# Mode multiplication of a Fourier tower as three fp16 products of high and low parts

**Profile.** The page is one execution under the profiler, slowest core; times in us unless marked ns, Lnnn a source line. Parts: engine busy times, 40 slices in busy tenths (PEclk is TensorE's granted clock), DMA queues, the critical chain, the costliest instruction groups (busy, mean ns, idle before and its releaser), DMA issues.

```text
span 254.1 us, 8787 instructions; the slowest of 8 cores (252.0 to 254.1 us)
## 1 busy us (share of the span) xinstructions
PE 239.3 (94%) x3871; PEld 160.9 (63%) x3871; DVE 152.8 (60%) x381; ACT 119.1 (47%) x243; POOL 100.5 (40%) x100
## 2 busy tenths in 40 slices
PE   8998999999999999999999999999999879999791
PEld 4688855557987465779745657987453545574461
DVE  6151548753533976462469763543886766877784
ACT  2153348753534787363358853533785411732140
POOL 6000073640392066008033640399996132352322
PEclk9997999999999999999999999999999897999998
DMA  3960008991171000000820000000000000000000
GB/s 67 258 212 3 3 1 250 233 374 69 55 279 48 3 3 0 6 3 3 240 92 3 4 3 4 3 3 3 3 3 0 0 3 0 1 3 0 0 3 21
DMA packets 3623, 14.33 MB, mean 56 GB/s; under 512 B 996, under 2 KB 1313, under 8 KB 3458
## 3 DMA queue, kind: packets, MB, share of 16 engines
q1 hardware_dynamic: 3500, 13.68, 17.6%
q10 hardware_dynamic: 86, 0.09, 0.3%
HBM read 13.64 MB, written 0.13 MB: 54 GB/s over the span
## 4 chain that ended last, share of the span: by engine, by line
PE 85%; DVE 7%; ACT 4%; issue 2%; POOL 1%; DVEq 0%
PE banks_d L764 5%; PE banks_b L764 4%; PE banks_c L764 4%; PE banks_b L571 4%; PE banks_a L764 4%; PE banks_b L686 3%; PE banks_d L686 3%; PE banks_a L686 3%; PE banks_c L686 3%; PE banks_d L571 3%; PE banks_b L816 2%; PE banks_a L783 2%; PE banks_d L783 2%; PE banks_c L783 2%; PE banks_a L973 2%
## 5 line engine op out<-in xcount | busy, mean ns | idle before, releaser
L423 POOL TENSOR_TENSOR q_full<-pack_rest,q_w_spread 128x1024 f32<-128x1024 f32 x3 | 5.8, 1928 | 41.5 <-ACT q_w_spread L1043 28.4
L443 POOL CAST gs_h<-mode_products 128x384 f16<-128x384 f32 x18 | 9.0, 502 | 27.7 <-ACT mode_products L1063 27.7
L445 POOL TENSOR_TENSOR gs_l<-mode_products,gs_h 128x384 f16<-128x384 f32 x18 | 18.0, 998 | 1.4
L1029 ACT ACTIVATE s_block_diagonal<-s_spectrum 32x384 f32<-32x384 f32 x24 | 12.9, 537 | 9.4 <-DVE s_spectrum L1141 5.5
L571 PE MATMUL banks_b<-zeros 128*128 128x512 f16 x54 | 16.8, 449 | 0.0
L1080 ACT ACTIVATE s_block_diagonal<-banks_c 64x256 f16<-64x256 f32 x8 | 2.8, 374 | 23.5 <-PE banks_c L896 23.4
L521 POOL TENSOR_TENSOR s_block_diagonal<-s_block_diagonal,minus_half 128x2 f32<-128x2 f32 x8 | 5.5, 694 | 20.0 <-DVE s_block_diagonal L1249 20.0
L1201 DVE SCALAR_TENSOR_TENSOR r_l<-banks_b,r_h 128x512 f16<-128x512 f32 x16 | 10.3, 685 | 5.1 <-ACT r_h L1053 5.1
L1201 DVE SCALAR_TENSOR_TENSOR r_l<-banks_c,r_h 128x512 f16<-128x512 f32 x16 | 10.3, 686 | 4.2 <-ACT r_h L1053 4.2
L1201 DVE SCALAR_TENSOR_TENSOR r_l<-banks_a,r_h 128x512 f16<-128x512 f32 x16 | 10.3, 685 | 4.1 <-ACT r_h L1053 4.1
L1201 DVE SCALAR_TENSOR_TENSOR r_l<-banks_d,r_h 128x512 f16<-128x512 f32 x16 | 10.3, 686 | 3.5 <-ACT r_h L1053 3.4
(11 more groups left out here) (395 smaller groups left out, 747.0 us busy)
## 6 DMA issues: line engine op xcount, KB each, us to landing
mode_weights<-in_w_modes SPq DMA_DIRECT2D x12, 768.0 KB, 8.5
mode_weights<-in_split SPq DMA_DIRECT2D x1, 2024.0 KB, 10.1
head_acc<-in_x_head SPq DMA_DIRECT2D x8, 64.0 KB, 8.9
pack_half<-in_half SPq DMA_DIRECT2D x1, 312.0 KB, 11.1
pack_token<-in_token SPq DMA_DIRECT2D x1, 298.0 KB, 8.5
pack_last<-in_last SPq DMA_DIRECT2D x1, 256.0 KB, 9.1
pack_rest<-in_rest SPq DMA_DIRECT2D x1, 201.0 KB
pack_fwd<-in_fwd SPq DMA_DIRECT2D x1, 160.0 KB, 2.8
```

The lines of the kernel that those rows point to most:

```text
L423: P.tensor_tensor(t.q_full[:], c["eye"][:, None, None, :].broadcast_to((128, OP, MID, Y16)), t.a_rep[:, :, l, :, None].broadcast_to((128, ...
L443: P.tensor_copy(y_spectrum(t, 0, n), t.g_full[n % 2]).then_inc(gp_high, 1)
L445: P.tensor_tensor(y_spectrum(t, 1, n), t.g_full[n % 2], y_spectrum(t, 0, n), ALU.subtract).then_inc(gp_low, 1)
L1029: A(placed(t, g, k), spread(t, g, k), cp).then_inc(bd_act, 1)
```

**Starting point.**

| what | us |
|---|---|
| median of three runs | 264.58 |
| lowest and highest of them | 256.3, 265.14 |
| profiled execution, its own time | 255.85 |
| its span on the slowest core | 254.1 |
| busy in the span: PE | 239.3 (94%) |
| DVE | 152.8 (60%) |
| ACT | 119.1 (47%) |
| POOL (GpSimd) | 100.5 (40%) |
| chain that ended last | PE 85%, DVE 7%, ACT 4% |

**Reference program.**

```python
# B, S, D_A, D_V, D_U, L, M1, M2 = 16, 64, 3, 32, 1, 4, 12, 12   (here 64 images)
def fourier_layer(x, fw_i):
    x_ft = jnp.fft.rfft2(x, s=(M, N), norm='ortho')
    w_lo = fw_i[0, ..., 0] + 1j * fw_i[0, ..., 1]
    w_hi = fw_i[1, ..., 0] + 1j * fw_i[1, ..., 1]
    lo = jnp.einsum('bixy,ioxy->boxy', x_ft[:, :, :M1, :M2], w_lo)
    hi = jnp.einsum('bixy,ioxy->boxy', x_ft[:, :, -M1:, :M2], w_hi)
    out_ft = jnp.zeros(x_ft.shape, dtype=x_ft.dtype)
    out_ft = out_ft.at[:, :, :M1, :M2].set(lo)
    out_ft = out_ft.at[:, :, -M1:, :M2].set(hi)
    return jnp.fft.irfft2(out_ft, s=(M, N), norm='ortho')
...
for i in range(L):
    x1 = fourier_layer(h, fw[i])
    x1 = jax.nn.relu(conv1x1(x1, w1_w[i], w1_b[i]))
    x1 = conv1x1(x1, w2_w[i], w2_b[i])
    h = h + x1
h = conv1x1(h, q1_w, q1_b); h = jax.nn.relu(h); h = conv1x1(h, q2_w, q2_b)
```

**Change tried.** From the second layer on, mode weights and placed state are each held as a high and a low fp16 part, and each product is the sum of high x high, high x low and low x high in one accumulation. GpSimd splits the mode weights, in six pieces a group (18 a layer), in part among the pieces of `g_split`. The mode weights of all layers from the second on are loaded into one fp32 tile; the fp16 halves lie in the other. ACT places nearly all high parts, DVE two of them and all twelve low parts. The first layer stays fp32. The layout of the block-diagonal tile has its 64 weight columns side by side now (before, 6 elements apart), and the constants and views follow it. On TensorE `lift(l, 0)` stands ahead of the third `d_product`, a `fill` is ahead of each group's mix (two of them taken from later places), the products are copied out in six larger steps instead of nine, and the transposes go in the order of the groups. The fp16 token weights lie in the fp32 block-diagonal tile now, free after the first layer; some head work on GpSimd moves by a layer. The core of the diff:

```diff
-    t.s_bd = sb("s_block_diagonal", [128, KYG, J4, 64, KXI])
+    t.s_bd = sb("s_block_diagonal", [128, KYG, J4, KXI, 64])
+    t.s_hl = sb("s_block_diagonal_halves", [128, 2, KYG, J4, KXI, 64], f16)
+    t.w_hl = [t.modes[0][:, g].rearrange("p j x o -> p (j x o)").bitcast(f16).rearrange("p (a n) -> p a n", a=2) for g in range(KYG)]
...
-            return (t_banks(l) + even_banks(l))[g]
+            return t_banks(l)[g % 2]
 
         def lift_pair(l, g):
-            return pairs[ROLES[l][g % 2]]
-
-        def mix_bank(l, n):
-            return (even_banks(l) + t_banks(l))[n % 4]
+            return pairs[ROLES[l][g % 2 if l == 0 else 1 - g // 2]]
...
+                def mode_split(l, g, n):
+
+                    count = ((l - 1) * KYG + g) * PIECES + n
+                    if n == 0:
+                        pool.wait_ge(ld_modes[1][g], 16 * l)
+                        pool.wait_ge(mix_ps, (l - 1) * STEPS + 2 * (g + 1))
+                    part = slice(256 * n, 256 * n + 256)
+                    whole, high, low = t.modes[1][:, g].rearrange("p j x o -> p (j x o)")[:, part], t.w_hl[g][:, 0, part], t.w_hl[g][:, 1, part]
+                    P.tensor_copy(high, whole).then_inc(modes_high, 1)
+                    pool.wait_ge(modes_high, count + 1)
+                    P.tensor_tensor(low, whole, high, ALU.subtract).then_inc(modes_low, 1)
+
+                def g_split(l, between):
                     for n in range(GP):
+                        if n in between:
+                            mode_split(l + 1, *divmod(between[n], PIECES))
...
+                g_split(0, {3: 0, 4: 1, 5: 2})
+                for n in range(3, KYG * PIECES):
+                    mode_split(1, *divmod(n, PIECES))
...
+                mode_split(2, 0, 0)
+                mode_split(2, 0, 1)
+                g_split(1, {n: n + 1 for n in range(1, GP)})
+                for n in range(GP + 1, KYG * PIECES):
+                    mode_split(2, *divmod(n, PIECES))
...
-                def mix(l, g):
-
-                    pe.wait_ge(bd_act, 2 * (l * KYG + g + 1))
-                    pe.wait_ge(bd_dve, 2 * (l * KYG + g + 1))
-                    pe.wait_ge(ld_modes[l % 2][g], 16 * (l // 2 + 1))
-                    for x3 in range(KX3):
-                        n = g * KX3 + x3
-                        if n == 0:
-
-                            pe.wait_ge(s_add, l * KYG + 2)
-                        if n == 2:
-
-                            pe.wait_ge(s_add, (l + 1) * KYG)
-                        if n >= 4:
-
-                            products_copied(pe, l, n - 4)
-                        for j in range(J4):
-                            for p in range(KXP):
-                                o = mix_bank(l, n)[64 * p:64 * p + 64, 0:256].rearrange("p (c j o) -> p c j o", c=2, j=J4)
-                                last = mm(o[:, :, j], t.s_bd[:, g, j, :, 2 * x3 + p], t.modes[l % 2][:, g, j, 2 * x3 + p], start=True, stop=True)
+                def lift(l, g):
+
+                    for a in range(2):
+                        lift_part(l, g, a)
+                        if a == 0:
+                            fill(l, 1, 1)
+
+                def mix_step(l, g, part):
+
+                    step = 2 * g + part
+                    if step == 0:
+
+                        pe.wait_ge(s_add, l * KYG + 2)
+                    if step == 2:
+
+                        pe.wait_ge(s_add, (l + 1) * KYG)
+                    if step >= 4:
+
+                        products_copied(pe, l, step - 4)
+
+                def mix_out(l, g, part, x3, p, j):
+
+                    first = 256 * (x3 % 2)
+                    return mix_bank(l, 2 * g + part)[64 * p:64 * p + 64, first:first + 256].rearrange("p (c j o) -> p c j o", c=2, j=J4)[:, :, j]
+
+                def mix_whole(g):
+
+                    pe.wait_ge(bd_act, placed_by_act(0, g, 1))
+                    pe.wait_ge(bd_dve, placed_by_dve(0, g, 3))
+                    pe.wait_ge(ld_modes[0][g], 16)
+                    for part in range(2):
+                        mix_step(0, g, part)
+                        for x3 in ((0, 1), (2,))[part]:
+                            for j in range(J4):
+                                for p in range(KXP):
+                                    x = 2 * x3 + p
+                                    last = mm(mix_out(0, g, part, x3, p, j), t.s_bd[:, g, j, x], t.modes[0][:, g, j, x], start=True, stop=True)
                         last.then_inc(mix_ps, 1)
...
+                def mix_halves(l, g):
+
+                    if g == 0:
+                        pe.wait_ge(bd_dve, placed_by_dve(l, g, 2))
+                    pe.wait_ge(bd_low, ((l - 1) * KYG + g + 1) * K4)
+                    pe.wait_ge(modes_low, ((l - 1) * KYG + g + 1) * PIECES)
+                    for part in range(2):
+                        mix_step(l, g, part)
+                        for x3 in ((0, 1), (2,))[part]:
+                            for j in range(J4):
+                                for a, b in ((0, 0), (0, 1), (1, 0)):
+                                    for p in range(KXP):
+                                        at = 64 * (KXI * j + 2 * x3 + p)
+                                        last = mm(mix_out(l, g, part, x3, p, j), t.s_hl[:, a, g, j, 2 * x3 + p], t.w_hl[g][:, b, at:at + 64], start=(a + b == 0), stop=(a == 1))
+                        last.then_inc(mix_ps, 1)
...
+                    if l == 0:
+                        for g in range(KYG):
+                            lift(l, g)
+                        fill(l, 1, 1)
+                        for g in range(KYG):
+                            mix_whole(g)
+                    else:
                         fill(l, 3)
+                        d_product(l, 0)
+                        d_product(l, 1)
+                        lift(l, 0)
+                        d_product(l, 2)
+                        lift(l, 1)
+                        lift(l, 2)
                         for g in range(KYG):
-                            d_product(l, g)
-                    lift(l)
-                    fill(l, 1, 1)
+                            fill(l, 1)
+                            mix_halves(l, g)
                     for g in range(KYG):
-                        mix(l, g)
-                    for g, k in ((0, 0), (1, 0), (0, 1), (1, 1)):
-                        to_channels(l, g, k)
-                    for k in range(2):
-                        to_channels(l, 2, k)
+                        for k in range(2):
+                            to_channels(l, g, k)
...
+                def place_high(l, g, ks):
+
+                    act.wait_ge(s_add, l * KYG + g + 1)
+                    for k in ks:
+                        A(placed(t.s_hl[:, 0, g], k), spread(t, g, k), cp).then_inc(bd_act, 1)
...
+                        spectrum_out(l, 0)
+                        place_high(l, 0, (0, 1))
+                        spectrum_out(l, 2)
+                        place_high(l, 1, range(K4))
+                        place_high(l, 2, (0, 1))
+                        products_out(l, 0)
+                        place_high(l, 2, (2, 3))
+                        products_out(l, 2)
+                        products_out(l, 4)
...
+                def place_low(l, g, ks):
+
+                    for k in ks:
+                        if g == 0 and k >= 2:
+                            dve.wait_ge(bd_dve, placed_by_dve(l, g, k))
+                        else:
+                            dve.wait_ge(bd_act, placed_by_act(l, g, k))
+                        V.tensor_tensor(placed(t.s_hl[:, 1, g], k), spread(t, g, k), placed(t.s_hl[:, 0, g], k), ALU.subtract).then_inc(bd_low, 1)
...
+                        state(l, 0)
+                        dve.wait_ge(s_add, l * KYG + 1)
+                        for k in (3, 2):
+                            V.tensor_copy(placed(t.s_hl[:, 0, 0], k), spread(t, 0, k)).then_inc(bd_dve, 1)
+                        place_low(l, 0, (3, 2))
+                        state(l, 1)
+                        place_low(l, 0, (0, 1))
+                        place_low(l, 1, (0,))
+                        state(l, 2)
+                        place_low(l, 1, (1, 2, 3))
+                        products_out(l, 1)
+                        place_low(l, 2, range(K4))
+                        products_out(l, 3)
+                        products_out(l, 5)
...
-    return bank[:, 0:SLAB].rearrange("p (k b n) -> p k b n", k=K4, b=B)[:, :, first:first + 3:2]
-
-
-def placed(t, g, k):
-
-    return t.s_bd[C * k:C * k + C, g].rearrange("p j (n k) x -> p j n k x", k=K4)[:, :, :, k]
+    return bank[:, 0:SLAB].rearrange("p (n b c) -> p n b c", b=B, c=2)[:, :, first:first + 3:2]
+
+
+def placed(part, k):
+
+    return part[C * k:C * k + C, :, :, 16 * k:16 * k + 16]
```

More of the change, by code:

```diff
@@ L89, in dft_constants @@
     c4, s4 = cx.reshape(K4, KXI, S), sx.reshape(K4, KXI, S)
-    fwd_x = np.zeros((BH, S, 2, K4, BH, 2, KXI))
+    fwd_x = np.zeros((BH, S, 2, K4, KXI, BH, 2))
```

(125 more changed lines are left out.)

53 lines of the change are left out of this document (26 added, 27 removed).

**Predicted.** The prediction took TensorE to bound the changed stretch: 1.9 us saved a layer, 1.1 given back waiting for DVE, so 0.8 a layer and 2.4 us in all, about 1%; it predicted 261.5 us, range 253 to 266.

**After the run.** The edit cost 7.3% of the run time.

| what | before | after |
|---|---|---|
| median | 260.94 us (4 runs, 256.3 to 265.14) | 275.34 us (4 runs, 274.39 to 275.85) |
| ratio of the times | 1 | 1.073, 95% interval 1.068 to 1.078 |
| span of the profiled execution, slowest core | 254.1 us | 274.1 us |
| granted clock of that core | 0.976 | 0.914 |

The change makes the kernel 7.3% slower.

What follows compares the result with a forecast made beforehand.

Steps and rivals of the forecast that it cites:

- 144 fp32 passes at 57.5 ns become 216 fp16 matmuls at about 30 ns: Mode multiplication in three of four layers: TensorE's 8.4 us become 6.5 us, 1.9 us less a layer.
- The figure of 29.6 ns: Time at which an fp16 matmul of 48 columns goes out, behind the forecast's about 30 ns for 64 columns.
- nothing of this reaches TensorE: GpSimd's 18 pieces a layer, 1.0 us each, fit in its waits within a layer of about 47 us.
- DVE's chain gives back 1.1 of the 1.9 us: Before the mixes, TensorE waits about 0.7 us for DVE's subtractions; the last mix starts some 0.4 us late.
- The strongest case against: Short fp16 matmuls cost 57.5 ns each: mix 12.4 us, 4 us more in three layers; slower by over 2%: 0.16.
- The sum: Whole kernel: 0.8 us less a layer, 2.4 us in all, about 1%, to 261.5 us.

**Why the prediction was wrong.**

Forecast: 261.5 us, 1% faster. Measured: 275.34 us, 7.3% slower (1.068 to 1.078).

**Main cause.** DVE's new subtractions (two inputs in SBUF) are held up by GpSimd instructions that read SBUF, and the change puts GpSimd's new splits of the mode weights exactly beside them. A subtraction takes 549 ns by itself; in the changed kernel the mean is 800, 910 and 840 ns in the second, third and fourth layers. For twelve a layer that is 3.0 + 4.3 + 3.5 = 10.8 us, and in the third and fourth layers TensorE's last mix waits for the last of them on all eight cores. The third layer's last mix ended 19.9 us after its first forward product; with the splits moved in time away from the subtractions, 17.0; with the split of the head's weights moved away as well, 14.5, with all of the work still done and against 15.0 in the kernel before. Of the 5.4 us between 19.9 and 14.5, 4.3 are the longer subtractions and 0.8 the last group of mixes at half the clock (2.13 us instead of 1.35); this sum is an estimate. The trace of the changed kernel shows the same: single subtractions of 2.33 and 1.29 us beside GpSimd instructions of 1.92 and 1.25 us. With GpSimd filling constants instead of splitting, in a nearly unbroken row, the subtractions beside the fills took 0.57 us (one run).

The Trainium skill says the same under SBUF — State Buffer, "Who interferes with whom": a DVE instruction with two SBUF inputs contends with a GpSimd instruction that reads SBUF, not with one that only writes it. The 0.57 us beside fills and the 2.16 us beside a 2.31 us product agree. Of the ports that the two engines share it says there that "it's an exclusive lock"; that the last two subtractions, of 2.33 and 1.29 us, end 0.4 us after the GpSimd instruction beside each agrees.

**Second cause, in the second layer.** On six of eight cores the last mix there starts 0.1 us after GpSimd's own last split, 1.1 to 1.7 us after the last subtraction. So GpSimd's work reaches TensorE there directly as well. How much of that lateness is contention again (beside DVE a cast of GpSimd took 0.72 us instead of 0.39) no run separates.

**Point by point.**

- *TensorE bounds the kernel, 144 fp32 passes at 57.5 ns become 216 fp16 matmuls at about 30 ns, 1.9 us less a layer.* Right in direction, too small: 72 matmuls take 1.33 us at the full clock, 18.5 ns each, 4.0 us a layer instead of 6.5, which is 4.4 us less work. The figure of 29.6 ns came from matmuls with 128x128 weights. What showed in the time was 2.3 us: with the low parts left out the third layer's last mix ended at 12.7 us, against 15.0. TensorE was without work for 1.1 us ahead of the last group, which ACT's placing released, and two more head products stand in that stretch.
- *A subtraction takes 0.55 us, and GpSimd has room for 18 us of pieces, so "nothing of this reaches TensorE".* This is the step that failed. The 0.55 us is right for a subtraction alone (0.549) and wrong beside GpSimd (0.80 to 0.91 in the mean). I asked whether GpSimd had time, and not what it does to the engine beside it. The time was short too: a piece took 1.19 us in the mean on the slowest core (1.07 in the median, 1.0 forecast); in the second layer the last mix waited for the last piece, and from the third layer's `t_product` to the next `d_product` it took 24.6 us instead of 23.65, and 23.5 with the pieces shrunk to two columns.
- *DVE's chain gives back 1.1 of the 1.9 us.* Undisturbed, the third layer gained 0.5 us where I forecast 0.8, but that is two errors that nearly cancel: without low parts the gain was 2.3 us, not 1.9, and the undisturbed subtractions gave back 1.8 of it (14.5 us against 12.7), not 1.1.
- *The clock.* It was not in the sum. While TensorE waits for DVE the granted clock goes from 1.00 to 0.50; the next group takes 2.13 us instead of 1.33, and from the last mix to `w1_mix` it takes 3.75, 4.5 and 5.4 us in the three layers instead of 3.05, 3.1 and 3.6, together 3.9 us more. In the third layer it stayed at 1.00 with the low parts left out, and also with the subtractions undisturbed.
- *The strongest case against (fp16 matmuls at 57.5 ns, 276 us)* hit the time by luck: the matmuls take 18.5 ns, and the cause was another.
- *The sum.* The base of 264.58 us less 2.4 is 262.2, not 261.5; and the base was the median of three runs, which with the fourth became 260.94 us. Neither changes the outcome.

**What stays open.** No run changed GpSimd's pieces or the subtractions in the second layer, which takes 5.85 us more up to its first `t_product` than before; that contention is at work there too is read from its subtractions (800 ns) alone. With GpSimd's work moved out of the way entirely in the third layer, the kernel still took 272.67 us (ratio 1.064). GpSimd came late to the y transform, and from the third layer's `t_product` to the next `d_product` it took 28.1 us instead of 24.6. In the fourth layer four cores ran the forward product at a lower clock after that wait, and on the other four TensorE stood inside its mixes for up to 2.9 us. These stands end 1.1 to 1.6 us after a transfer of instructions has landed, in 95 of 95 cases, but no run varied them. So a schedule that keeps the third layer's 0.5 us for the whole kernel was not found.

**What to carry to other kernels.**

Before giving GpSimd elementwise work, look for DVE instructions in the same stretch with two SBUF inputs, or casts within SBUF: GpSimd being free does not mean that its work is free. If DVE's chain gates TensorE there, price each such instruction with the longest GpSimd instruction that can stand in front of it, and add what TensorE loses at half clock after the wait. To test it, move the GpSimd work in time rather than take it away, and read the durations of DVE's instructions, not its waits.

**What the runs showed of the hardware.**

- A subtraction of 32x384 in SBUF takes 549 ns alone and up to 2.33 us beside a GpSimd product of 128x1024; GpSimd's own pieces grow too, the subtraction of 128x256 from 667 to 867 ns and the cast from 392 to 735 ns at most.
- A fill by GpSimd leaves the subtraction alone (0.57 us) but slows DVE's cast from 0.36 to 0.64 us.
- fp16 matmuls of 64 columns with 128x64 weights, going in turn to the lower and upper 64 rows of the output, go out every 18.5 ns. Full 128x128 fp16 matmuls of 512 columns go out every 219 ns here (16 in 3.50 us at the end of the kernel before), which is 27 ns for 64 columns; so the narrow ones must overlap in part (an estimate from these two rows). The Trainium skill lists two such tiles of 128x64 under TensorEngine Tiling (Array Packing), "Available Configurations"; the 18.5 ns agree with that. The fp32 form had 57.5 ns a pass in the kernel before.
- TensorE's stands without an awaited engine (0.6 to 4.6 us, 95 in eight traces) all end 1.1 to 1.6 us after a 16 KB transfer of kind "instruction" has landed.
